# Moving the weighing of the kept rows from ScalarE's last stage to GpSimd's expert stage

**Profile.** One profiled execution on the slowest core, in us unless ns is written; L12 is line 12 of the kernel. 1 busy time (PEld: TensorE's weight loads), 2 busy tenths in 40 slices (PEclk: granted clock), 3 DMA queues, 4 the chain that ended last, 5 costly groups with the idle time before them and its releaser, 6 DMA issues. The chain is left out here.

```text
span 422.1 us, 8065 instructions
## 1 busy us (share of the span) xinstructions
PE 398.7 (94%) x2284; PEld 318.8 (76%) x2284; DVE 328.5 (78%) x1158; ACT 310.6 (74%) x634; POOL 281.5 (67%) x291
## 2 busy tenths in 40 slices
PE   8899999999999999988898999999999989999990
PEld 7667777767767777755797888888887779999990
DVE  3656887887788888776417999999997468988985
ACT  3877777777787777778657878878877887777760
POOL 4245578877887777775450366666667729999992
PEclk9999999999999999999899999999999999999997
DMA  8671255442111211400024222433211033333312
GB/s 244 236 256 51 71 175 169 158 145 84 60 41 56 56 34 30 131 6 8 6 58 127 81 54 86 141 115 90 64 39 44 18 127 97 104 101 128 125 51 75
DMA packets 27087, 39.49 MB, mean 94 GB/s; under 512 B 4718, under 2 KB 10861, under 8 KB 27042
## 3 DMA queue, kind: packets, MB, share of 16 engines
q1 hardware_dynamic: 22656, 34.71, 25.7%
q0 software_dynamic: 4096, 4.08, 3.3%
q10 hardware_dynamic: 290, 0.18, 0.2%
HBM read 22.16 MB, written 21.23 MB: 103 GB/s over the span
## 5 line engine op out<-in xcount | busy, mean ns | idle before, releaser
L1115 POOL DMA_INDIRECT moe_dram<-e_out,s_in x64 | 66.9, 1046 | 53.4 <-ACT e_out L1063 37.3
L236 POOL DMA_INDIRECT slots_dram<-rows,slot_all x64 | 63.4, 991 | 39.4 <-DVE slot_all L705 24.9
L180 PEld LDWEIGHTS bank<-res_out,h 128*128 128x128 f32 x480 | 63.2, 196 | 6.2 <-ACT bank L208 1.5
L180 PE MATMUL bank<-res_out,h 128*128 128x128 f32 x480 | 64.1, 280 | 1.1 <-ACT bank L208 1.1
L408 PE MATMUL bank<-probT,x_in 128*128 128x512 f32 x128 | 57.8, 593 | 0.8 <-issue 0.8
L169 ACT ACTIVATE h<-bank,vecs 128x512 f32<-128x512 f32 x64 | 43.3, 684 | 18.9 <-PE bank L164 18.7
L559 ACT ACTIVATE prob<-bank,nmax 128x512 f32<-128x512 f32 x64 | 43.9, 690 | 14.3 <-DVE nmax L666 14.3
L1052 ACT ACTIVATE h<-bank,vecs 128x512 f32<-128x512 f32 x64 | 44.0, 691 | 13.9 <-PE bank L1002 8.3
L666 DVE TENSOR_REDUCE nmax<-bank 128x1 f32<-128x512 f32 x64 | 44.0, 692 | 7.3 <-PE bank L399 7.2
L1272 POOL TENSOR_SCALAR res<-y,mean,rs 128x128 f32<-128x128 f32 x56 | 48.1, 868 | 2.4 <-issue 2.0
L1156 DVE TENSOR_TENSOR hL<-h,hH 128x512 fp32r<-128x512 f32 x64 | 45.9, 717 | 2.2
(11 more groups left out here) (162 smaller groups left out, 1012.4 us busy)
## 6 DMA issues: line engine op xcount, KB each, us to landing
slots_dram<-empty_t SPq DMA_DIRECT2D x4, 1056.0 KB, 7.7
s_in<-slots_dram SPq DMA_DIRECT2D x16, 264.0 KB, 2.7
xt_in<-x_T SPq DMA_DIRECT2D x16, 256.0 KB, 3.2
x_in<-x_tok SPq DMA_DIRECT2D x16, 256.0 KB, 2.6
moe_dram<-zero_t SPq DMA_DIRECT2D x4, 1024.0 KB, 5.1
moe<-moe_dram SPq DMA_DIRECT2D x16, 256.0 KB, 2.9
out<-res SPq DMA_DIRECT2D x14, 256.0 KB, 2.0
wi_in<-inter_w SPq DMA_DIRECT2D x8, 256.0 KB, 3.1
```

The source lines that it names most:

```text
L180: mm = pe.matmul(R, h2[:, u, c, j * P:(j + 1) * P], res_out[:, c], start=False, stop=(c == IC - 1), skip_group_check=True)
L236: po.indirect_dma_start(out=slots_dram, out_offset=bass.IndirectOffsetOnAxis(ap=slot_all[:, b, j:j + 1], axis=0), in_=rows[:, b, j], in_of ...
L1115: po.indirect_dma_start(out=moe_dram, out_offset=bass.IndirectOffsetOnAxis(ap=s_in[:, t % RING, j, D:D + 1].bitcast(U32), axis=0), in_=e_o ...
```

**Starting point.**

| what | before |
|---|---|
| median of 3 runs, lowest, highest | 421.77, 421.71, 424.86 us |
| the profiled execution: its own time, its span | 423.88 us, 422.1 us |
| busy over the span: PE, DVE, ACT, POOL | 398.7, 328.5, 310.6, 281.5 us |
| expert stage, 290 to 310 us: PE, DVE, ACT, POOL | 20.00, 19.49, 15.77, 13.06 us |
| 330 to 340 us: PE, DVE, ACT, POOL | 8.75, 4.00, 9.14, 6.60 us |
| last stage, 400 to 410 us: PE, DVE, ACT, POOL | 10.00, 8.22, 7.61, 9.67 us |
| granted TensorE clock, share of full speed | 0.989 |

**Computes.**

```python
x = layernorm(x + attention(x))                 # (16, 512, 128)
n = layer_norm(x) * nw + nb
combine, dispatch = top1_gate(n, wg, capacity)   # 8 experts, 1024 rows each
h = gelu(dispatched @ inter_w + inter_b)
moe = combine * (h @ output_w + output_b)
coef = softmax(n @ res_coef)
res_mlp = gelu(n @ res_inter_w + res_inter_b) @ res_output_w + res_output_b
x = layernorm(x + coef[0] * res_mlp + coef[1] * moe)
```

**Change tried.** GpSimd multiplies each batch of `rows` by its factor in place, one operation of 128x512 numbers per tile of the expert stage, behind that tile's give-back. It first waits until all scatters out of `rows` have ended. ScalarE's 64 multiplications (128x128 each) in the last stage are gone, and so is `y0`: VectorE reads `rows`. The tiles of the last stage are placed anew over those of the expert stage, so VectorE's first sum waits for the last up-product (`in_done`).

```diff
             def gpsimd(po):
...
                 po.wait_ge(moe_zeroed, 64)
+                for k in range(2):
+                    po.wait_ge(scattered[k], 16 * J * NB // 2)
+
+                def weigh(b):
+                    po.tensor_tensor(rows[:, b, :, 0:D], rows[:, b, :, 0:D],
+                                     coef_all[:, b, :, 3:4].broadcast_to([P, J, D]), ALU.mult).then_inc(y0_ready, 1)
 
                 def step(t, e, k):
                     if real(t - 2):
                         give_back(t - 2, k % 2)
+                    if t < NB:
+                        weigh(t)
...
             def scalar(act):
-                def weigh(b, u):
-                    wait(act, y1_ready, J * (b - 1))
-                    for j in range(J):
-                        act.activation(y0[:, u, j], rows[:, b, j, 0:D], ACT.Copy, scale=coef_all[:, b, j, 3:4])\
-                            .then_inc(y0_ready, 1)
-
                 def step(b, u, k):
...
-                        if b < NB - 1:
-                            if c == 1:
-                                weigh(b - 1, 1 - u)
-                            if c == 2:
-                                bias_in(act, b, k)
-                        elif b == NB - 1 and c < 2:
-                            weigh(b - 1 + c, (b - 1 + c) % 2)
+                        if b < NB - 1 and c == 2:
+                            bias_in(act, b, k)
...
-                act.wait_ge(s_ready, NB)
-                for b in range(EARLY):
-                    weigh(b, b % 2)
                 res_high(act, EARLY + 2, EARLY % 2)
...
-                    ve.wait_ge(y0_ready, J * (b + 1))
+                    ve.wait_ge(y0_ready, b + 1)
...
-                                                y0[:, b % 2, j], ALU.mult, ALU.add).then_inc(y1_ready, 1)
+                                                rows[:, b, j, 0:D], ALU.mult, ALU.add).then_inc(y1_ready, 1)
...
+                ve.wait_ge(in_done, IC * NT)
                 for b in range(EARLY):
                     first(b, b)
...
-            place.enter_context(nc.sbuf_tensor("pad", [P, 6144], F32))
-            moe = place.enter_context(nc.sbuf_tensor("moe", [P, 4, J, D], F32))
-            y0 = place.enter_context(nc.sbuf_tensor("y0", [P, 2, J, D], F32))
             y1 = place.enter_context(nc.sbuf_tensor("y1", [P, 4, J, D], F32))
             y2 = place.enter_context(nc.sbuf_tensor("y2", [P, 2, J, D], F32))
             res = place.enter_context(nc.sbuf_tensor("res", [P, 2, J, D], F32))
+            moe = place.enter_context(nc.sbuf_tensor("moe", [P, 4, J, D], F32))
```

More of the change, by code:

```diff
@@ L135, in build @@
         y1_ready = sem("y1_ready")
+        y0_ready = sem("y0_ready")
+        in_done = sem("in_done")
         def wait(eng, s, n):
@@ L955, in experts @@
             sL_ready = sem("sL_ready")
-            in_done = sem("in_done")
             h_ready = sem("h_ready")
@@ L1189, in residual @@
             moe_loaded = [sem(f"moe_loaded{i}") for i in range(4)]
-            y0_ready = sem("y0_ready")
             y2_ready = sem("y2_ready")
@@ L1307, in moe_first @@
                     for j in range(J):
-                        ve.scalar_tensor_tensor(y1[:, k, j], moe[:, k, j], coef_all[:, b, j, 2:3], y0[:, u, j],
+                        ve.scalar_tensor_tensor(y1[:, k, j], moe[:, k, j], coef_all[:, b, j, 2:3], rows[:, b, j, 0:D],
                                                 ALU.mult, ALU.add).then_inc(y1_ready, 1)
```

**Predicted.** The prediction took GpSimd to end last, its expert-stage lag of 3.2 us less 2.31 us of idle time leaving 0.9 us, with ScalarE's 1.11 us not cashed: 421.77 + 0.9 = 422.7 us, range 419.5 to 427.5.

**Outcome.** The kernel now needs 3.4% more time.

The changed kernel takes 437.56 us (median of 4 runs, 436.76 to 438.87), the kernel before 423.31 us (421.71 to 424.87, the three runs told above and one more). The ratio is 1.034, with a 95% interval of 1.028 to 1.040: slower by some 14 us. The profiled spans are 435.8 and 422.1 us, 13.7 apart.

The account below looks back on a forecast made before the run.

Parts of the forecast that it names:

- a balance of GpSimd's and ScalarE's lists: Over expert and last stages: GpSimd's lag leaves 0.9 us at the end; ScalarE's 1.11 us of relief can't be cashed.
- 0.9 us of loss: At the kernel's end: what remains of GpSimd's 3.2 us lag after its final idle time absorbs 2.31 us.
- ScalarE doesn't bound the last stage; its relief is worth at most 1.11 us.: Last stage: TensorE runs nearly without a break; its one wait for ScalarE, at the stage's start, costs 1.11 us.
- GpSimd falls 0.23 us behind per tile, 3.2 us in all, of which 0.9 reach the end.: Expert stage: give-back 5.06, weighing 1.27 and issue 0.30 make 6.63 us against a 6.40 us tile, over 14 tiles.
- VectorE goes on at its pace.: Expert stage: the sum kept the tile's period at 6.40 us and charged VectorE nothing for the weighing.
- the hold on VectorE as the strongest way to the other side: Expert stage: VectorE loses half of 14 weighings of 1.27 us, 9 us, about 431 us; slower by over 1%: 0.18.
- the likeliest case: Whole kernel: 422.7 us, with a chance of 0.74 for a time within 1%.

**Why the prediction was wrong.**

The forecast was 422.7 us, no change, from a balance of GpSimd's and ScalarE's lists: 0.9 us of loss upon 421.77, where some 14 us were measured upon 423.31. The main cause of the measured 437.56 us is another: GpSimd's weighing holds up one VectorE operation in each of 14 tiles of the expert stage by 1.16 to 1.29 us, 17.8 us in all, in a stage where VectorE was busy 19.49 of 20 us. With the weighing replaced by a GpSimd operation at least as long (1.35 us) that raises only 128x4 numbers to a power, the kernel took 422.16 us; with the weighing left and a part of VectorE's subtractions cut, 421.98 us.

The accounts by the two traces: the 14 stretched VectorE operations hold 17.8 us in excess, and VectorE ends its last subtraction of the expert stage 18.7 us later (343.07 us, before 324.37). The 0.9 us between is small slowing that I didn't follow up. Of the 18.7 us, 4.0 were absorbed: TensorE's first down-product of the last stage began 7.0 us after that subtraction before (331.34 us) and begins 3.0 us after it now (346.06). So the last stage starts 14.7 us later there. Some 1.0 us comes back in it, and the span ends 13.7 us later. The timelines of VectorE and TensorE before:

```profile
323.68 0.69 DVE L1156 TENSOR_TENSOR hL<-h,hH 128x512 fp32r<-128x512 f32 x1
...
331.34 1.05 PE L180 MATMUL bank<-res_out,h 128*128 128x128 f32 x8
```

And in the changed kernel:

```profile
342.38 0.69 DVE L1165 TENSOR_TENSOR hL<-h,hH 128x512 fp32r<-128x512 f32 x1
...
346.06 1.05 PE L182 MATMUL bank<-res_out,h 128*128 128x128 f32 x8
```

Point by point:

- *ScalarE doesn't bound the last stage; its relief is worth at most 1.11 us.* Near the mark. With the weighing gone from ScalarE and a power of 128x4 numbers in its place on GpSimd, the kernel took 0.9966 of the time before (0.9935 to 0.9996), about 1.4 us less, with 0.2 to 2.8 us in the interval. TensorE's wait of 1.11 us for ScalarE as the last stage begins isn't in the changed kernel's trace.
- *GpSimd falls 0.23 us behind per tile, 3.2 us in all, of which 0.9 reach the end.* Wrong in its sizes. I priced the weighing at 1.27 us and the issue behind it at 0.30. With the weighing left and a part of VectorE's subtractions cut, the weighing took 1.07 us, and the issue 0.17 to 0.22 in ten tiles and 0.47 to 0.50 in four, 0.28 on average. A GpSimd tile so needs 5.06 us of give-back, 1.07 and 0.28, which is 6.41 us, no more than the tile's 6.40 within the reading. No lag built up: in that kernel GpSimd's last give-back ended at 338.65 us, as before the change (338.42), and its list in the last stage started at 345.32 us, 0.9 earlier than before (346.25), where I had it 3.2 later.
- *VectorE goes on at its pace.* This step failed, and it carried the sum: the weighing was added to GpSimd's list alone. I did name the hold on VectorE as the strongest way to the other side, at half of each weighing, 9 us and 431 us. The mechanism was right, the size too small: VectorE loses the whole weighing (1.07 us) and some 0.2 us more, 1.27 on average. I gave it no share in the likeliest case.

The timeline of GpSimd behind the second point, with the weighing left and a part of VectorE's subtractions cut:

```profile
337.25 1.40 POOL L1116 DMA_INDIRECT moe_dram<-e_out,s_in  x1 [0.30 <-issue]
345.32 1.42 POOL L1260 TENSOR_TENSOR rs<-ve,expo 128x4 f32<-128x4 f32 x1 [6.67 <-DVE ve L1349]
```

The trace of the kernel before could have told. In its attention stage GpSimd does operations of the same size; here is its timeline there:

```profile
91.30 1.27 POOL L889 TENSOR_TENSOR xtL<-xt_in,xtH 128x512 fp32r<-128x512 f32 x1 [0.18 <-ACT xtH L546]
...
114.47 1.27 POOL L889 TENSOR_TENSOR xtL<-xt_in,xtH 128x512 fp32r<-128x512 f32 x1
...
149.20 1.28 POOL L889 TENSOR_TENSOR xtL<-xt_in,xtH 128x512 fp32r<-128x512 f32 x1
```

And VectorE's timeline, one small multiplication of 128x8 numbers per batch:

```profile
91.73 0.86 DVE L709 TENSOR_TENSOR coef_all<-gex,grec 128x8 f32<-128x8 f32 x1
...
115.11 0.66 DVE L709 TENSOR_TENSOR coef_all<-gex,grec 128x8 f32<-128x8 f32 x1
...
149.85 0.65 DVE L709 TENSOR_TENSOR coef_all<-gex,grec 128x8 f32<-128x8 f32 x1
...
173.02 0.16 DVE L709 TENSOR_TENSOR coef_all<-gex,grec 128x8 f32<-128x8 f32 x1
```

Alone, at 173.02 us, it takes 0.16 us. In all eleven batches where GpSimd's `xtL` runs beside it, it takes 0.58 us or more and ends within 0.03 us of `xtL` (92.59 and 92.57, 115.77 and 115.74, 150.50 and 150.48). The forecast took its price from GpSimd's own times there, the same 1.27 us each time, and these show nothing of it, as GpSimd isn't the one that is held. What the hold cost in that stage no run shows; VectorE wasn't full there (8.29 us busy of the 10 from 90 to 100 us).

The Trainium skill, page "SBUF — State Buffer", section "Who interferes with whom", states that a VectorE instruction with two SBUF inputs contends with a GpSimd instruction that reads SBUF, and that casts and copies in a 2-port mode contend as well, the loser being blocked rather than slowed. The trace agrees in kind: both a TENSOR_TENSOR (0.69 to 1.97 us) and a CAST (0.42 to 1.58 us) were held, by as much as the weighing takes and a little more. Whether the casts here ran in a 2-port mode no trace shows.

**What to carry to other kernels.**

When work of this kind and size moves to GpSimd in a stage where VectorE is nearly full, count its time on VectorE's list too: here 1.07 us of weighing cost VectorE 1.27 us a tile on average. Before moving it, look in the trace for VectorE operations that are longer than their like while GpSimd works, rather than at GpSimd's own durations. A hold costs only what the held engine can't make good: the same weighing was free once about 1.5 us of VectorE's work in each tile was cut.

**What the runs showed that I had not expected.**

- GpSimd operations as long as another don't hold VectorE alike. The power of 128x4 numbers ran 1.35 us beside a CAST of 0.58, a TENSOR_TENSOR of 0.69 and a CAST of 0.42 us, none of them stretched; the weighing of 128x512 ran 1.07 us and held VectorE 1.16 to 1.29. Whether the amount of data or the kind of operation makes the difference, and how the hold grows between these two sizes, wasn't measured. The Trainium skill, page "SBUF — State Buffer", section "Who interferes with whom", states that the one who issues first has the shared ports for the whole instruction. As the records stand, the run with the power differs from that: a subtraction of two SBUF operands began 0.28 us after the power, inside its 1.35 us, and wasn't held. The measurement decides.
- VectorE was held although its record starts first: at 294.38 us, 0.34 before the weighing's record. The 14 weighings behind a give-back took 1.06 to 1.09 us each, so none of them was the one held. GpSimd may lose time too: with each batch weighed twice, the first two weighings of the stage took 1.48 and 1.49 us beside VectorE's `wiL` and `woL`.
- With each batch weighed twice, VectorE got no turn between two weighings in a row: one operation was held 2.28 us through both.
